# Product-key expert layer: one joined table, one gather per pick, eight picks a batch

### Which function is being tuned?

```python
x = x + l1f(layernorm(x))
# l1f, for each of the 128 tokens t, with xn = layernorm(x):
#   8 heads, 8 picks each: idx[t, 64] in 0..4095, and scores[t, 8, 8]
#   soft = softmax(scores, axis=-1)                   # over the 8 picks of a head
#   dots[t, n] = sum_c xn[t, c] * key_in[idx[t, n], c]
#   out[t]     = sum_n soft[t, n] * gelu(dots[t, n]) * key_out[idx[t, n]]
# key_in, key_out: 4096 x 256, float32
```

### Which lines change?

`key_in` and `key_out` are joined on the host into one table of 4096 x 512, so one gather brings both rows of an expert (2 KB per token). The 64 gathers are issued without a loop, straight from the columns of `idx`, into four buffers of eight picks each, and a gather waits for VectorE only when its buffer is taken up again. VectorE works by batches of eight: one product and one reduction for the dot products of a batch, and, after the next batch's dot products, eight accumulations. Gelu runs once for each batch.

```diff
-        PLACES = 8
-        rows = area(8192, PLACES, 256)
+        BATCHES = 4
+        rows = area(8192, BATCHES, 8 * 512).rearrange("p b (k n) -> p b k n", k=8)
+        coef = area(6608, 64)
+        prod = area(512, 2048)
...
-            indices(0, 0)
-            for ph in range(2):
...
-                        if ph == 0:
-                            nc.vector.tensor_tensor(prod[:, m * 256:m * 256 + 256], xn[:, :], rows[:, u, :], ALU.mult
...
-                            nc.vector.tensor_reduce(dots[:, bass.ds(n, 1)], prod[:, m * 256:m * 256 + 256], AX, ALU.add
...
-                            nc.vector.scalar_tensor_tensor(acc, rows[:, u, :], soft[:, bass.ds(n, 1)], acc,
-                                                           ALU.mult, ALU.add).then_inc(gacc, 1)
...
+            def down(h):
+                dve.wait_ge(batch_in[h % BATCHES], 128 * (h // BATCHES + 1))
+                S.link(nc.vector.tensor_tensor(heads(prod, 8), rows[:, h % BATCHES, :, 0:256], bc(xn[:, :], 1, 8),
+                                               ALU.mult))
+                S.link(nc.vector.tensor_reduce(dots[:, h * 8:h * 8 + 8], heads(prod, 8), AX, ALU.add), f"dots{h}")
+
+            def up(h):
+                S.eng.wait_ge(*S.at("act", f"gelu{h}"))
+                S.link(nc.vector.tensor_tensor(coef[:, h * 8:h * 8 + 8], soft[:, h * 8:h * 8 + 8],
+                                               dots[:, h * 8:h * 8 + 8], ALU.mult))
+                for k in range(8):
+                    c = coef[:, h * 8 + k:h * 8 + k + 1]
+                    S.link(nc.vector.scalar_tensor_tensor(acc, rows[:, h % BATCHES, k, 256:512], c, acc,
+                                                          ALU.mult, ALU.add), f"up{h}" if k == 7 else None)
+            S.link(nc.vector.memset(acc, 0.0))
+            down(0)
+            for h in range(1, 8):
+                down(h)
+                up(h - 1)
+            up(7)
             leave_dve(S, acc, None)
...
+            for h in range(8):
+                S.eng.wait_ge(*S.at("dve", f"dots{h}"))
+                nc.scalar.activation(dots[:, h * 8:h * 8 + 8], dots[:, h * 8:h * 8 + 8], ACT.Gelu
+                                     ).then_inc(*S.sig(f"gelu{h}"))
...
-            for ph, table in enumerate(("l1f_key_in", "l1f_key_out")):
-                b = ph * HK
-                with pool.Fori(0, HK // PLACES) as i:
-                    for u in range(PLACES):
-                        pool.wait_ge(gidx, i * PLACES + (u + 1 + b))
-                        pool.sem_inc(gturn, 1)
...
+            S.eng.wait_ge(*S.at("dve", "idx"))
+            for n in range(64):
+                h, k = n // 8, n % 8
+                if h >= BATCHES and k == 0:
+                    S.eng.wait_ge(*S.at("dve", f"up{h - BATCHES}"))
+                nc.gpsimd.indirect_dma_start(
+                    rows[:, h % BATCHES, k, :], None, d["l1f_keys"][:, :],
+                    bass.IndirectOffsetOnAxis(ap=idx.bitcast(U32)[:, n:n + 1], axis=0)
+                    ).then_inc(batch_in[h % BATCHES], 16)
```

More of the change, by code:

```diff
@@ L1723, in program @@
         idx = area(5440, 64)
-        PLACES = 8
-        idxc = area(5504, PLACES).bitcast(U32)
-        rows = area(8192, PLACES, 256)
+        BATCHES = 4
+        rows = area(8192, BATCHES, 8 * 512).rearrange("p b (k n) -> p b k n", k=8)
         dots = area(6544, 64)
-        prod = area(6608, 1024)
+        coef = area(6608, 64)
+        prod = area(512, 2048)
         acc = area(7632, 256)
         soft = area(7888, 64)
-        gidx, grow_, gused = sem("gather_index_ready"), [sem(f"rows_gathered{i}") for i in range(PLACES)], sem("rows_used")
-        gacc, gturn = sem("rows_accumulated"), sem("gather_turn")
-        HK = 64
+        batch_in = [sem(f"rows_gathered{i}") for i in range(BATCHES)]
         def l1f_pe(S):
@@ L1792, in l1f_dve @@
             S.link(nc.vector.scalar_tensor_tensor(idxf, rf[:, 0:64], 64.0, rf[:, 64:128], ALU.mult, ALU.add))
-            S.link(nc.vector.tensor_copy(idx.bitcast(U32), idxf))
+            S.link(nc.vector.tensor_copy(idx.bitcast(U32), idxf), "idx")
             S.link(nc.vector.tensor_copy(soft, pkv))
             softmax_dve(S, heads(soft, 8), 8, 8, "soft")
[L1798 to L1802, removed]
@@ L1803, in l1f_dve @@
-            indices(0, 0)
-            for ph in range(2):
-                b = ph * HK
[L1807 to L1810, removed]
-                        if ph == 0:
-                            nc.vector.tensor_tensor(prod[:, m * 256:m * 256 + 256], xn[:, :], rows[:, u, :], ALU.mult
-                                                    ).then_inc(gused, 1)
-                            dve.wait_ge(gused, n + 1)
-                            nc.vector.tensor_reduce(dots[:, bass.ds(n, 1)], prod[:, m * 256:m * 256 + 256], AX, ALU.add
-                                                    ).then_inc(gacc, 1)
-                        else:
-                            dve.wait_ge(gacc, n + b)
-                            nc.vector.scalar_tensor_tensor(acc, rows[:, u, :], soft[:, bass.ds(n, 1)], acc,
-                                                           ALU.mult, ALU.add).then_inc(gacc, 1)
[L1821 to L1837, removed]
@@ L1838, in l1f_dve @@
-            dve.wait_ge(gacc, 2 * HK)
+            def down(h):
[11 more added lines that the diff above has]
+                                                          ALU.mult, ALU.add), f"up{h}" if k == 7 else None)
@@ L1842, in l1f_act @@
             softmax_act(S, heads(soft, 8), "soft")
-            S.eng.wait_ge(*S.at("dve", "dots"))
-            nc.scalar.activation(dots, dots, ACT.Gelu).then_inc(*S.sig("gelu"))
+            for h in range(8):
+                S.eng.wait_ge(*S.at("dve", f"dots{h}"))
+                nc.scalar.activation(dots[:, h * 8:h * 8 + 8], dots[:, h * 8:h * 8 + 8], ACT.Gelu
+                                     ).then_inc(*S.sig(f"gelu{h}"))
         def l1f_pool(S):
@@ L1849, in l1f_pool @@
             nc.gpsimd.tensor_tensor(var, var, mhalf[:, 0:2], ALU.pow).then_inc(*S.sig("bn_rstd"))
-            for ph, table in enumerate(("l1f_key_in", "l1f_key_out")):
-                b = ph * HK
-                with pool.Fori(0, HK // PLACES) as i:
-                    for u in range(PLACES):
-                        pool.wait_ge(gidx, i * PLACES + (u + 1 + b))
-                        pool.sem_inc(gturn, 1)
-                        nc.gpsimd.indirect_dma_start(
-                            rows[:, u, :], None, d[table][:, :],
-                            bass.IndirectOffsetOnAxis(ap=idxc[:, u:u + 1], axis=0)).then_inc(grow_[u], 16)
+            S.eng.wait_ge(*S.at("dve", "idx"))
[7 more added lines that the diff above has]
+                    ).then_inc(batch_in[h % BATCHES], 16)
         Vt = area(0, 256)
@@ L2486, in arrays_of @@
                key_rows=np.full((2, 4 * 896), 256, np.float16), ctxR=np.concatenate([ctxT[128:192], ctxT[128:192]]),
-               l0f_w1=a["L0_ffn_w1"], l0f_w2=a["L0_ffn_w2"], l1f_key_in=a["L1_ffn_key_in"],
-               l1f_key_out=a["L1_ffn_key_out"], l3f_Wv=a["L3_ffn_Wv"], l3f_Wo=a["L3_ffn_Wo"])
+               l0f_w1=a["L0_ffn_w1"], l0f_w2=a["L0_ffn_w2"],
+               l1f_keys=np.concatenate([np.asarray(a["L1_ffn_key_in"]), np.asarray(a["L1_ffn_key_out"])], axis=1), l3f_Wv=a["L3_ffn_Wv"], l3f_Wo=a["L3_ffn_Wo"])
     for l in LAYERS[:upto]:
```

### What does the profiler show before the change?

How to read it: one execution, slowest core, us unless ns; L and a number is a source line. 1 busy time by engine, 2 the same in 40 slices (tenths; PEclk the granted TensorE clock), 3 DMA queues, 4 the chain that set the end, 5 groups by cost and what they waited for, 6 DMA issues and landing times.

```text
span 3482.7 us, 58322 instructions
## 1 busy us (share of the span) xinstructions
PE 2662.1 (76%) x21227; PEld 1614.2 (46%) x21228; DVE 1878.0 (54%) x2602; ACT 1475.0 (42%) x1947; POOL 536.8 (15%) x410
## 2 busy tenths in 40 slices
PE   5777997657778840078889999999994688899446
PEld 3333554631226630033357777677774334455325
DVE  7998664357763357469932222222224799400453
ACT  2232984027875500011146666666640233599000
POOL 1110000000000006700023333333320212000000
PEclk8998997665689955589999999999995899899778
DMA  3445773343200023311122222222212354675232
GB/s 136 133 146 143 148 149 82 118 156 107 72 0 0 0 83 92 103 50 44 45 55 71 71 71 65 73 71 71 71 34 76 123 162 147 143 151 115 83 84 86
DMA packets 200526, 316.13 MB, mean 91 GB/s; under 512 B 50436, under 2 KB 147928, under 8 KB 199144
## 3 DMA queue, kind: packets, MB, share of 16 engines
q1 hardware_dynamic: 194280, 297.91, 31.1%
q0 software_dynamic: 6144, 16.79, 1.7%
HBM read 261.51 MB, written 53.12 MB: 90 GB/s over the span
## 4 chain that ended last, share of the span: by engine, by line
PE 55%; DVE 24%; issue 11%; ACT 4%; DMA 3%; POOL 2%; DVEq 1%; SPq 0%; ACTq 0%; POOLq 0%
PE ps L205 25%; PE ps L830 11%; DVE big L556 7%; PE ps L502 6%; PE ps L493 6%; DVE newmax L907 4%; PE ps L456 2%; PE ps L1443 1%; DVE big L565 1%; PE ps L194 1%; DMA big<-in_l1f_key_out,big 1%; ACT big L1317 1%; PE ps L2101 1%; PE ps L1115 1%; POOL big L1856 1%
## 5 line engine op out<-in xcount | busy, mean ns | idle before, releaser
L205 PE MATMUL ps<-big 128*128 128x512 f16 (+8 forms) x3708 | 748.7, 349 | 61.5 <-POOL big L650 42.0
L929 DVE TENSOR_TENSOR big<-big 128x1024 f16<-128x1024 f32 x196 | 240.1, 1225 | 587.7 <-ACT big L749 587.7
L205 PEld LDWEIGHTS ps<-big 128*128 128x128 f16 (+3 forms) x3708 | 377.8, 109 | 337.4 <-issue 50.6
L556 DVE TENSOR_REDUCE big<-ps 128x896 f32 (+1 forms) x448 | 461.5, 1080 | 13.1 <-PE ps L456 10.7
L830 PE MATMUL ps<-big 128*128 128x193 f16 x4704 | 424.4, 246 | 0.0
L830 PEld LDWEIGHTS ps<-big 128*128 128x128 f16 x4704 | 398.1, 97 | 46.8 <-DVE big L929 0.5
L411 ACT ACTIVATE big<-ps 128x1024 f32<-128x1024 f32 x392 | 400.3, 1023 | 38.1 <-PE ps L493 9.0
L953 POOL TENSOR_TENSOR big<-big 128x578 f16<-128x578 f32 x196 | 291.6, 1489 | 806.1 <-ACT big L755 806.1
L456 PE MATMUL ps<-big 128*128 128x448 f16 x896 | 256.6, 371 | 101.0 <-DVE big L556 94.8
L748 ACT ACTIVATE big<-ps 128x1024 f16<-128x1024 f32 x196 | 200.5, 1023 | 308.1 <-PE ps L205 308.1
L205 PE MATMUL ps<-big,weights_even 128*128 (+5 forms) x620 | 226.8, 472 | 113.3 <-ACT big L1289 49.0
(11 more groups left out here) (391 smaller groups left out, 2986.5 us busy)
## 6 DMA issues: line engine op xcount, KB each, us to landing
big<-in_ctx_tiles SPq DMA_DIRECT2D x196, 289.0 KB, 2.8
big<-keys_split SPq DMA_DIRECT2D x336, 112.0 KB
values<-big SPq DMA_DIRECT2D x28, 952.0 KB, 6.8
big<-values SPq DMA_DIRECT2D x56, 476.0 KB
keys_split<-big SPq DMA_DIRECT2D x56, 448.0 KB, 3.4
big<-in_ctxT SPq DMA_DIRECT2D x84, 224.0 KB
big<-in_l0f_w SPq DMA_DIRECT2D x16, 1024.0 KB, 7.6
big<-in_ctxT SPq DMA_DIRECT2D x28, 448.0 KB, 7.2
```

The source lines that it names most:

```text
L205: last = nc.tensor.matmul(out, a, b, start=(i == 0), stop=(i == len(pairs) - 1))
L556: nc.vector.tensor_reduce(maxes[:, bass.ds(b * 2 + j // 8, 1), 2 * (j % 8):2 * (j % 8) + 2].rearrange("p o h -> p (o h)"), ps[:, j % 2 * 2 ...
L929: nc.vector.tensor_tensor(Pl[:, u, :], P[:, u, :], Ph[:, u, :], ALU.subtract).then_inc(lo_done, 1)
```

### What were the times without the change?

| | before |
|---|---|
| median of 3 runs | 3486.64 us (3484.03 to 3495.32) |
| profiled execution: own time, span | 3484.52 us, 3482.7 us |
| TensorE busy (PE) | 2662.1 us, 76% |
| VectorE busy (DVE) | 1878.0 us, 54% |
| ScalarE busy (ACT) | 1475.0 us, 42% |
| GpSimd busy (POOL) | 536.8 us, 15% |
| 64 gathers from `key_in`, busy and mean | 61.0 us, 954 ns |
| 64 gathers from `key_out`, busy and mean | 60.7 us, 948 ns |

### What was expected?

GpSimd's gathers were taken to set the serial 166 us phase, with VectorE the other candidate after halving. The phase would end at 1396 to 1404 us, not 1478.0, saving 74 to 82 us: 3409 us, range 3397 to 3426.

### What happened to the run time?

Change in run time: -1.7%.

The kernel after takes 3430.7 us (median of 4 runs, 3422.89 to 3439.54), against 3487.93 us (median of 4) before. The ratio is 0.9834, with a 95% interval of 0.9804 to 0.9864: faster by 57 us, where 78 were forecast, and 5 us above the upper end of the range. The gain of 1.7% is clear of the noise but under 2%: by a mark of 2% the two kernels count as the same, to which the forecast gave a chance of 0.02.

A forecast was written before the change was run, and what follows sets the result against it.

The forecast's parts named there:

- The transfer should keep up: Gather phase, DMA: the data needs 210 to 238 GB/s, and 102 GB/s at a share of 0.35 scales to about 290.
- The forecast's way to a slower kernel: Gather phase: if scattered rows limit to 102 GB/s, 16.8 MB take 164 us, time about 3497 us; chance of slower 0.02.
- a gather every 1.1 to 1.25 us: GpSimd in the gather phase: descriptor work is per row, so 64 gathers of 128 rows take 70 to 80 us.
- two separate limits of a batch: Per batch of eight picks: 9.1 us of VectorE against 8.8 to 10 us of GpSimd.
- a tail of 9.6 us: End of the gather phase: last batch lands at 1394 us, then 9.6 us of work end it at 1404.
- The forecast's slower case: Gather phase: GpSimd keeps 1.25 us a gather, and the phase ends at 1404 us against 1478.0.
- the forecast's terms are 1.25 and 2: Landing of a batch: GpSimd at 1.25 us a gather, and 2 us added after the first batch's 9 us of gathers.
- The central forecast: Whole kernel: 3409 us, 78 us saved; chance of faster 0.96.
- its cases of 74 and 82: Gather phase: us saved against an end at 1478.0, if it ends at 1404 (GpSimd at 1.25 us) or 1396 to 1397 (VectorE).
- VectorE's own sizes: Each batch on VectorE: product and reduction 4.6 us, eight accumulations at 485 ns plus a short link 4.1, coefficient 0.3.
- 9.1 us a batch: VectorE's work for eight picks; eight batches after a first landing at 1323.5 us end at 1396 to 1397.

### Why the direction was right and the size was not

**The main cause of the gain: half as many gathers.** GpSimd issued 128 gathers 1.256 us apart while TensorE stood idle, and the change made them 64. With the new buffers, batches and unrolled issue kept, but two gathers of 1 KB rows a pick in place of one of 2 KB, the kernel took 3507.0 us against 3484.0 before: 128 gathers in place of 64 turn a gain of 57 us into a loss of 23. The stretch from the index cast to the last accumulation was 185.6 us there, 106 with 64 gathers, 166 in the kernel before. That the halved count is the gain, and that the gathers lie on the critical path, had been forecast: 60.1 of 61.6 us of the difference in span lie in this stretch. The removed index copies let the first gather start 2.7 us sooner after the cast, where 3 were forecast. At the pace of the gathers the removed copies, hand-offs and loops gained nothing visible: the gap between two gathers is 0.30 us in both kernels.

**"The transfer should keep up" held.** At twice the bytes a gather the DMA engines had a share of 0.64 and moved 183 GB/s. With 2 KB rows in the loops of before, the kernel took 1.0016 times as long (1.0001 to 1.0032), with a pace of 1.31 us ((1483.60 - 1316.75)/127) in place of 1.26. The forecast's way to a slower kernel, 102 GB/s as a limit of scattered rows, did not exist. But a landing does take about 1 us longer: 3.7 us in the median, not 2.7.

**The first step that failed, and the larger: a gather every 1.1 to 1.25 us, whatever VectorE does.** The gap between gathers stayed 0.30 us, and an undisturbed gather took 0.95, so that 1.25 is the floor and 1.1 was never reached; the mean was 1.40 us ((1398.62 - 1310.47)/63). The reason is a coupling that the forecast put at nothing: it took the work of VectorE and that of GpSimd as two separate limits of a batch. A gather that starts while VectorE runs the 2.3 us product with both operands in SBUF is held until after its end, and took 1.9 to 3.0 us. The product of 256 elements in the kernel before took 0.43 us, and no gather started inside one; the product over eight picks is longer than the 1.25 us from gather to gather, and each of the seven products that ran during the gathers held one. With xn read from PSUM instead, and the product at the same 2.29 us, gathers beside it took 0.95 us and the stretch shrank from 105.9 to 98.2 us. So the holds of the product are worth 7.7 us; those of the accumulations, 1.0 us in the new kernel and 1.3 in this run, are read from the traces alone.

**The second step that failed: a tail of 9.6 us.** Behind the last landing the forecast counted one product, one reduction and one batch of accumulations. But the code accumulates a batch only after the next one's dot products, so the second-last batch's 4.4 us of accumulations also stands behind the last landing, between the last reduction and the last accumulations: 13.3 us. Accumulating each batch at once made the tail 9.3 us; alone it won only 1.3 us of the stretch, as VectorE's products then fell worse on the starts of gathers (90.9 us from first to last instead of 88.2). With each batch accumulated at once and xn read from PSUM the stretch was 94.2 us and the kernel 3416.1 us against 3484.3, 68 us in place of 57.

**The sum.** The forecast's slower case, a gather every 1.25 us, comes to 91.5 us for the stretch, and it measured 105.9. Of the difference of about 14.3 us, 9.2 are holds and 3.7 the tail. The remaining 1.4 were not tried apart; the last batch's product started 3.9 us after its last gather, where the forecast's terms are 1.25 and 2, which makes 0.6 of them. The central forecast, 78 us saved, lay midway between its cases of 74 and 82, which adds 4 us to the miss, and the medians differ by 57 us where the stretch differs by 60. Together that is the miss of 21 us. VectorE's own sizes and its 9.1 us a batch were right.

### What carries over to other kernels?

Count the gathers first: here an indirect gather of 128 rows cost GpSimd 1.25 us whether its rows were 1 or 2 KB, so joining tables that are read with the same index halves GpSimd's part of the stage; the stage itself went from 166 to 106 us. When work on VectorE is batched beside GpSimd's gathers, compare the length of its instructions with two SBUF operands with the time from one gather's start to the next, and move one operand to PSUM where it is small and fixed. Write out the tail of a software pipeline in program order: whatever was delayed by one batch stands there twice.

### What did the runs show of the hardware that I had not expected?

A gather held by a VectorE instruction ends 0.81 to 0.83 us after that instruction, whether this is a product of 2.29 us or one of 0.42: it loses about the time that the instruction still had to run, so one gather took 3.00 us, 2.05 more than the 0.95 of an undisturbed one. An order of 0.1 us decides: a gather that started 0.09 us ahead of a product took 0.95 us, one that started 0.03 us behind a product 0.94, and one that started 0.11 us behind a product 3.00. The reductions of 2.29 us, with one operand, held none of the seven gathers that started inside one in the kernel after, and neither did the product once its second operand lay in PSUM.

The Trainium skill, "SBUF — State Buffer", section "Who interferes with whom", states that a VectorE instruction with two SBUF inputs contends with a GpSimd instruction that reads SBUF, its second input coming through an interface that both share. By that rule the product with both operands in SBUF blocks a gather, which reads its indices there, and the one with an operand in PSUM does not; this case's traces agree, with 1.89 to 3.00 us against 0.95. The Trainium skill, same page, section "SBUF: two separate sides", says that whichever of the two starts first holds the shared ports for its whole instruction. For a VectorE instruction that had run for 0.11 us or more the traces of these products agree. For the gather they do not, as a product that started at 1345.74, 0.17 us into a gather of 0.95 us, still took its 2.29 us. Nor do they for two starts close together: the product that started at 1368.02, 0.03 us ahead of a gather, took 2.35 us, and the gather was not held.

The pause of 0.30 us between two gathers is the same with and without a wait, a semaphore increment and a loop around them. What it is made of was not tried.
